# The first difference of the three-way bf16 split of q and k: from ScalarE's copy and GpSimd to VectorE, read from PSUM

**Trace summary.** One profiled execution on the slowest core, in us unless ns is written; L12 is line 12 of the kernel. 1 busy time (PEld: TensorE's weight loads), 2 busy tenths in 40 slices (PEclk: granted clock), 3 DMA queues, 4 the chain that ended last, 5 costly groups with the idle time before them and its releaser, 6 DMA issues.

```text
span 956.4 us, 25087 instructions; the slowest of 8 cores (949.9 to 956.4 us)
## 1 busy us (share of the span) xinstructions
PE 862.2 (90%) x9992; PEld 608.6 (64%) x9992; DVE 562.8 (59%) x1625; ACT 517.1 (54%) x814; POOL 290.5 (30%) x355
## 2 busy tenths in 40 slices
PE   6976676999999999899999999999999998988896
PEld 2432555787786558787875467787855587777443
DVE  2443223766663677776645687767546767656256
ACT  2432135666645566666654666676465666654442
POOL 0002002454420244544311354545112443532011
PEclk9995577999999999999999999999999999999899
DMA  5793104424320033333400224242200424240000
GB/s 134 186 301 108 33 6 121 114 78 116 79 69 2 16 100 85 97 95 78 122 2 1 74 64 127 76 115 71 66 1 16 110 75 114 78 116 13 1 0 11
DMA packets 70795, 73.35 MB, mean 77 GB/s; under 512 B 8199, under 2 KB 67607, under 8 KB 70423
## 3 DMA queue, kind: packets, MB, share of 16 engines
q1 hardware_dynamic: 70391, 71.61, 28.4%
q10 hardware_dynamic: 288, 0.14, 0.1%
HBM read 16.45 MB, written 0.99 MB: 18 GB/s over the span
## 4 chain that ended last, share of the span: by engine, by line
PE 70%; DVE 10%; SPq 9%; issue 5%; ACT 3%; DMA 2%; POOL 1%; POOLq 0%; DVEq 0%; ACTq 0%
PE psum L732 11%; PE psum L783 10%; PE psum L487 8%; PE psum L515 6%; PE psum L404 6%; PE psum L439 6%; SPq L347 5%; PE psum L454 5%; PE psum L466 5%; DVE z_tok L1081 4%; PE psum L496 3%; SPq L360 3%; DVE neg_max L1092 2%; PE psum L528 2%; PE psum L562 2%
## 5 line engine op out<-in xcount | busy, mean ns | idle before, releaser
L821 ACT ACTIVATE probs<-psum 121x968 f32<-121x968 f32 x144 | 141.2, 981 | 145.6 <-PE psum L466 145.4
L1092 DVE TENSOR_REDUCE neg_max<-psum 121x8 bf16<-121x968 f32 x144 | 167.4, 1162 | 54.5 <-PE psum L439 33.4
L1390 POOL TENSOR_TENSOR rstd<-veps,minus_half 121x4 f32<-121x4 f32 x64 | 64.6, 1009 | 295.3 <-DVE veps L1076 295.3
L1004 ACT ACTIVATE h1T<-psum,ecols 128x484 f32<-128x484 f32 x128 | 84.1, 664 | 88.6 <-PE psum L732 84.2
L732 PE MATMUL psum<-x1T,w 128*128 128x484 f32 x256 | 125.4, 580 | 0.0
L783 PE MATMUL psum<-h1T,w 128*128 128x484 f32 x256 | 123.6, 569 | 0.0
L439 PEld LDWEIGHTS psum<-k_stack,q_stack 96*121 96x121 bf16 (+1 forms) x1152 | 83.3, 139 | 56.0 <-issue 26.6
L439 PE MATMUL psum<-k_stack,q_stack 96*121 96x121 bf16 (+1 forms) x1152 | 92.7, 225 | 27.2 <-DVE neg_max L1092 12.9
L454 PE MATMUL psum<-q_stack,k_stack 96*121 96x121 bf16 (+1 forms) x1152 | 90.1, 222 | 1.6 <-ACT probs L821 1.1
L487 PE MATMUL psum<-probs,v_one 121*32 121x121 f32 x2304 | 90.1, 274 | 0.9 <-issue 0.3
L466 PE MATMUL psum<-ident_b,neg_max 121*121 121x121 bf16 x1152 | 89.1, 221 | 0.4 <-DVE neg_max L1092 0.4
(11 more groups left out here) (141 smaller groups left out, 1340.9 us busy)
## 6 DMA issues: line engine op xcount, KB each, us to landing
q_stack<-q_part SPq DMA_DIRECT2D x216, 121.0 KB, 2.4
k_stack<-k_part SPq DMA_DIRECT2D x216, 121.0 KB, 2.4
x1T<-in_x SPq DMA_DIRECT2D x16, 468.8 KB, 4.8
w<-in_w SPq DMA_DIRECT2D x2, 2048.0 KB, 15.3
out<-acc SPq DMA_DIRECT2D x3, 242.0 KB
wo<-in_wo SPq DMA_DIRECT2D x1, 512.0 KB, 5.4
bo_rows<-in_bo_rows SPq DMA_DIRECT2D x1, 512.0 KB, 7.0
wq<-in_wq SPq DMA_DIRECT2D x1, 512.0 KB, 6.0
```

What stands on the lines that cost most here:

```text
L821: act.activation(probs[b % 2][0:T, :].rearrange("p (a c) -> p a c", a=2), psum[0:T, 2:4, 0:C], ACT.Exp, scale=MLA_SCALE if unit == 0 else ...
L1004: act.activation(h1T[:, c * C:(c + 1) * C], bank(c), ACT.Gelu, bias=ecol(f"bf1_{c}", e)).then_inc(gelu1_done.sem, 1)
L1092: dve.tensor_reduce(neg_max[b % 2][0:T, :].rearrange("p (a h) -> p a h", a=2), psum[0:T, 0:2, 0:C].rearrange("p a (h k) -> p a h k", h=HG) ...
L1390: pool.tensor_tensor(dst[0:T, 0:m], src[0:T, 0:m], minus_half[0:T, 0:m], ALU.pow).then_inc(rstd_sig.sem, 1)
```

**Starting point.**

- time, median of 3 runs: 967.49 us (966.53 to 969.47)
- profiled execution, its own time: 958.22 us
- its span, slowest core: 956.4 us (cores 949.9 to 956.4)
- TensorE matmul busy: 862.2 us, 90%
- VectorE busy: 562.8 us, 59%
- ScalarE busy: 517.1 us, 54%
- GpSimd busy: 290.5 us, 30%
- chain that ended last: TensorE 70%, VectorE 10%, DMA queue of SyncE 9%, issue 5%, ScalarE 3%
- granted TensorE clock, mean of the slowest core: 0.955

**Reference program.**

```python
h = tok(x)                                   # conv over 5 frames, relu, batch norm; (128, 121, 128)
h = h + mla(layernorm(h))                    # 8 heads of 16, causal
x = layernorm(h)
def expert(x, ...):                          # for each of the 8 experts
    q, k, v = split(x @ Wqkv.T + bqkv, 3)    # 8 heads of 16
    attn = softmax((q * scale) @ k.T)
    x = layernorm(x + (attn @ v) @ Wo.T + bo)
    h = gelu(x @ W1.T + bf1); h = gelu(h @ W2.T + bf2)
    return layernorm(x + h)
keys = x @ gate_Wk.T + gate_bk
probs = softmax(keys @ expert_queries.T * D ** -0.5)
gated = top-2 of probs, rescaled
h = h + sum over experts of gated * expert(x)
```

**Modification.** The copy of q and k into `left` on ScalarE is gone; VectorE computes `left = (PSUM + bias) - top` in one instruction, for all units. It needs the PSUM bank until then, so TensorE's waits before it writes such a bank again go from the top part (`q_top`, `k_top`) to the difference (`q_rest`, `k_rest`). The places in VectorE's list: in the attention, q's at the end of step 0's extra work and k's at the beginning of step 1's; in the MLP, after the addition of experts 3 to 6; at the start, q's and k's of each unit together.

```diff
-        def rest(eng, q, unit, side):
+        def rest(eng, q, unit, side, i):
-            top_, done, parts, left = ((q_top, q_rest, q_part, q_left), (k_top, k_rest, k_part, k_left))[side]
+            top_, done, parts, left, low_ = ((q_top, q_rest, q_part, q_left, q_low),
+                                             (k_top, k_rest, k_part, k_left, k_low))[side]
             eng.wait_ge(top_.sem, top_.at(q, unit + 1))
-            eng.tensor_tensor(left[:, :], left[:, :], parts[parity(unit)][0][:, :],
-                               ALU.subtract).then_inc(done.sem, 1)
+            eng.wait_ge(low_.sem, low_.at(q, unit))
+            eng.scalar_tensor_tensor(left[:, :], bank(i), qk_bias(unit, side), parts[parity(unit)][0][:, :], ALU.add,
+                                     ALU.subtract).then_inc(done.sem, 1)
...
@@ TensorE
-                pe.wait_ge(q_top.sem, q_top.at(0, 3))
-                pe.wait_ge(k_top.sem, k_top.at(0, 3))
+                pe.wait_ge(q_rest.sem, q_rest.at(0, 3))
+                pe.wait_ge(k_rest.sem, k_rest.at(0, 3))
...
-                            pe.wait_ge(q_top.sem, q_top.at(q, e + 4))
+                            pe.wait_ge(q_rest.sem, q_rest.at(q, e + 4))
...
-                            pe.wait_ge(k_top.sem, k_top.at(q, e + 4))
+                            pe.wait_ge(k_rest.sem, k_rest.at(q, e + 4))
...
-                        reader, k = {0: (h1_done, 1), 2: (xT_done, 1), 3: (q_top, 2), 4: (k_top, 2), 5: (q_top, 3),
-                                     6: (k_top, 3), 7: (v_out, 2)}[e]
+                        reader, k = {0: (h1_done, 1), 2: (xT_done, 1), 3: (q_rest, 2), 4: (k_rest, 2), 5: (q_rest, 3),
+                                     6: (k_rest, 3), 7: (v_out, 2)}[e]
...
@@ ScalarE, top
                 act.wait_ge(proj.sem, proj.at(q, unit + 1))
-                act.wait_ge(low.sem, low.at(q, unit))
-                act.activation(left[:, :], bank(i), ACT.Identity, bias=qk_bias(unit, side))
                 act.wait_ge(arrived[par].sem, arrived[par].at(q, stack_count(unit) - stacking))
                 act.activation(parts[par][0][:, :], bank(i), ACT.Identity,
                                bias=qk_bias(unit, side)).then_inc(done.sem, 1)
...
@@ VectorE, start
-                rest(dve, 0, 0, 1)
+                rest(dve, 0, 0, 0, 5)
+                rest(dve, 0, 0, 1, 7)
                 low(dve, 0, 0, 1)
...
                 for unit in (1, 2):
-                    rest(dve, 0, unit, 1)
+                    for side in range(2):
+                        rest(dve, 0, unit, side, ((6, 7), (4, 6))[unit - 1][side])
                     low(dve, 0, unit, 1)
                     if unit == 1:
                         row_max(0, 1, 0, G)
...
@@ VectorE, attention
                 def more(e, b):
+                    after = (q, e + 3) if e + 2 < E else (n, 0)
+                    split = e + 2 < E or ahead and e + 2 == E
+                    if split and b == 1:
+                        rest(dve, *after, 1, 5)
...
+                    if split and b == 0:
+                        rest(dve, *after, 0, 4)
...
@@ VectorE, MLP
                     dve.tensor_tensor(yT[e % 2][:, :], y2[:, :], x1T[:, e * C:(e + 1) * C],
                                       ALU.add).then_inc(y_done.sem, 1)
+                    if ahead and 3 <= e < 7:
+                        rest(dve, n, *((1, 0), (1, 1), (2, 0), (2, 1))[e - 3], 7 - e % 2)
...
@@ GpSimd
-                    if split and b == 0:
-                        rest(pool, *after, 0)
-                        rest(pool, *after, 1)
...
-                    if ahead and e > 2 and e < 7:
-                        rest(pool, n, *((1, 0), (1, 1), (2, 0), (2, 1))[e - 3])
```

More of the change, by code:

```diff
@@ L575, in a_v @@
             def a_v(n):
-                pe.wait_ge(q_top.sem, q_top.at(n, 1))
+                pe.wait_ge(q_rest.sem, q_rest.at(n, 1))
                 for b in range(G):
@@ L619, in first @@
                 proj_q(0, 1, 4)
-                pe.wait_ge(q_top.sem, q_top.at(0, 2))
+                pe.wait_ge(q_rest.sem, q_rest.at(0, 2))
                 proj_k(0, 1, 6)
                 score_max(0, 1, 0, G)
-                pe.wait_ge(q_top.sem, q_top.at(0, 3))
-                pe.wait_ge(k_top.sem, k_top.at(0, 3))
+                pe.wait_ge(q_rest.sem, q_rest.at(0, 3))
+                pe.wait_ge(k_rest.sem, k_rest.at(0, 3))
             def turn(q, ahead):
@@ L691, in more @@
                         if e + 2 < E:
-                            pe.wait_ge(k_top.sem, k_top.at(q, e + 4))
+                            pe.wait_ge(k_rest.sem, k_rest.at(q, e + 4))
                         elif ahead:
-                            pe.wait_ge(k_top.sem, k_top.at(n, 1))
+                            pe.wait_ge(k_rest.sem, k_rest.at(n, 1))
                         pe.wait_ge(x1T_done.sem, x1T_done.at(q, e - 1))
@@ L838, in top @@
                 par = parity(unit)
-                proj, done, parts, left, low, arrived = ((q_proj, q_top, q_part, q_left, q_low, q_in),
-                                                         (k_proj, k_top, k_part, k_left, k_low, k_in))[side]
+                proj, done, parts, arrived = ((q_proj, q_top, q_part, q_in), (k_proj, k_top, k_part, k_in))[side]
                 act.wait_ge(proj.sem, proj.at(q, unit + 1))
-                act.wait_ge(low.sem, low.at(q, unit))
-                act.activation(left[:, :], bank(i), ACT.Identity, bias=qk_bias(unit, side))
                 act.wait_ge(arrived[par].sem, arrived[par].at(q, stack_count(unit) - stacking))
@@ L1407, in first @@
                     ahead_power(0, k)
-                rest(pool, 0, 0, 0)
                 low(pool, 0, 0, 0)
@@ L1412, in first @@
                 for unit in (1, 2):
-                    rest(pool, 0, unit, 0)
                     low(pool, 0, unit, 0)
```

**After the run.** Change in run time: +0.42%.

The changed kernel takes 970.63 us (median of 20 runs) where the kernel before takes 966.02 us (20 runs on the same chip): ratio 1.0042, 95% interval 1.0031 to 1.0054, about 4.1 us slower. The ratio is taken over the runs in which no die was held back, the medians over all twenty; so the medians differ by 4.6 us and not by 4.1.

What follows compares the result with a forecast made beforehand. TensorE was taken as the bound (busy 90% of the span). Terms 2.0 + 2.6 - 1.8 gave about 2.8 us of loss, less a little for shared waits, taken as 1.5 to 2: 969.0 us, range 964.5 to 974.5.

Steps and rivals of the forecast that it cites:

- within 0.3%: Whole kernel: no measurable change in time, predicted at 969.0 us; chance 0.50.
- Slower by over 0.3%: Whole kernel: the change makes it slower by more than 0.3%; chance 0.33, against 0.17 for faster by over 0.3%.
- 2.6 us for four operations at the start: Start: second score matmuls wait for four unit 2 operations behind the first row maximum, some 0.65 us each; 2.6 us lost.
- 0.65 us in each of three turns, 2.0 us: Expert MLP: TensorE's transposes also wait for unit 2's k subtraction behind VectorE's addition; 0.65 us per turn, 2.0 us lost.
- the credit of 1.8 us at the start: Start: split and stacking DMA chain begins 0.67 us earlier for units 0 and 1, losing perhaps 1.8 us in all.
- a little for shared waits: Deduction from the summed loss of about 2.8 us, for shared waits; 1.5 to 2 us was taken.
- That the attention neither gains nor loses: Attention: VectorE's added q and k operations fit into 2.3 us of slack before TensorE needs the row maximum; counted zero.
- The strongest alternative: Attention: VectorE's order makes row maxima late in all 27 units, 0.65 us on each path; 18 us, 985 us.

**Why the prediction was nearly right, and the one term that failed.**

**What made the kernel slower.** Two places, not the 41 us of work that VectorE took over. (a) At the start, both differences of unit 2's q and k stand in VectorE's list behind the first row maximum of expert 0, and TensorE may not go on to the second score matmuls before them: those started 2.41 us after the first ones before the change, and 4.8 us after it. (b) At the end of each turn's MLPs, TensorE's transposes wait for the difference of k that VectorE takes right behind the addition that they need anyway: 10.24 us in place of 9.55 us, in three turns. With the row maximum moved behind the split, (a) fell to 2.36 us; with ScalarE's copy and GpSimd's subtraction put back for that one operation per turn, (b) fell to 9.55 us. With both, the cores whose mean granted clock was 0.955 or more took 954.3 +- 0.6 us, beside 955.0 +- 0.5 us of the kernel before. The sum of the parts, with a gain of 0.55 us at the start that is told below, is 2.4 + 3 x 0.69 - 0.55 = 3.9 us; measured were 4.1 us (ratio 1.0042, 1.0031 to 1.0054). The wait of (a) has an echo: to the first exponential of expert 0 the start is 1.9 us longer than before, to that of expert 4 it is 2.2 us longer (92.9 for 90.6 us, means over 24 and 16 cores), and the granted clock is 0.5, which is 1.2 GHz, for 20.1 us of it in place of 18.1. With the row maximum moved both are gone (90.3 and 17.7 us).

**The time was forecast, the likeliest verdict not.** 969.0 us was predicted, with 964.5 to 974.5 as range and "within 0.3%" as the likeliest outcome; 970.63 us were measured, with a ratio of 1.0042, so 0.42% slower. Slower by over 0.3% had been given 0.33. That the two times lie only 1.6 us apart is in part luck: the forecast was 1.5 us of loss on top of the 967.49 us that three earlier runs of the kernel before had shown, and that kernel took 966.02 us here. The loss itself was 4.1 us, nearly three times the forecast.

**Both losses were sized right.** 2.6 us for four operations at the start: measured 2.4. 0.65 us in each of three turns, 2.0 us: measured 0.69, 2.07 in all, since the new operation takes 0.71 us.

**The step that failed is the credit of 1.8 us at the start**, with the further deduction "a little for shared waits", which rested on nothing. The prediction had the stacking DMAs that TensorE waits for begin 0.67 us earlier for units 0 and 1, and called that perhaps 1.8 us in all; twice 0.67 us is 1.34 us, and the rest was given no source. Measured:

- Unit 1: from ScalarE's copy of x to the first score matmuls, 13.49 us before and 12.94 us after, a gain of 0.55 us. On ScalarE the copy to SBUF started at 138.94 and the next instruction at 139.50 (core 7 of the kernel before), so that a copy shown as 0.67 us held up its successor by 0.56 us only. The price of this instruction in its chain was the distance to the next start, not its length.

```profile
138.94 0.67 ACT L843 ACTIVATE q_left<-psum,ecols 128x484 f32<-128x484 f32 x1 [2.07 <-PE psum L515]
139.50 0.66 ACT L847 ACTIVATE q_part<-psum,ecols 128x484 bf16<-128x484 f32 x1
```

- Unit 0: nothing that shows. From ScalarE's last relu of the convolution to the first exponential it is 50.57 us before and 50.53 us in the changed kernel's second run, as means of eight cores that scatter between 49.7 and 51.3 us; so the means alone would not exclude a few tenths, but the waits tell why there is nothing to gain. TensorE waits there for other DMAs, those of the rotary parts, which start behind TensorE's own rotary projections and VectorE's rotation; the split is done long before. On core 5 of the changed kernel (timeline, start and length in us, then the idle time and its releaser):

```profile
95.20 0.55 SPq L349 DMA_DIRECT2D k_stack<-k_part  x1
...
98.61 2.03 SPq L362 DMA_DIRECT2D q_stack<-r_part  x3
...
106.04 0.61 SPq L362 DMA_DIRECT2D k_stack<-r_part  x1
108.31 1.06 PE L441 MATMUL psum<-k_stack,q_stack 108*121 108x121 bf16 x8 [4.89 <-DMA k_stack<-r_part]
```

The split's last DMA starts at 95.20, the rotary part's last at 106.04. A shorter split moves nothing here. The trace before the change names the same releaser there (core 5), so this could have been read from it:

```profile
110.50 1.05 PE L439 MATMUL psum<-k_stack,q_stack 108*121 108x121 bf16 x8 [5.82 <-DMA k_stack<-r_part]
```

With 0.55 us in place of 1.8 us, the prediction's own terms give 2.6 + 2.0 - 0.55 = 4.05 us, beside the 4.1 us measured.

**That the attention neither gains nor loses was right.** Seven units of a turn take 110.51 us before and after. The row maximum that the new operation makes late still ends 1.7 us before TensorE's next score matmuls in the unit shown, and 0.9 us or more before them in every later unit on every core; and ScalarE's and GpSimd's savings are off the path: ScalarE's exponentials wait for TensorE for 159 us instead of 142 (means over eight cores). The strongest alternative, one late operation on the path of every one of 27 units (18 us), didn't happen. There are steps whose row maximum has no slack: after the start TensorE waits for one some 30 times per core. But the new operations stand directly ahead of none of those, and the waits come to 12.2 us before the change and 12.1 us after it.

**What stays open.** The whole-kernel ratios of the kernels with one place or both put right are too wide to show 2 us each; their verdict rests on the stretches and on the cores with a mean granted clock of 0.955 or more. Whether 66 moved operations bring a few tenths of a microsecond is not settled: 954.3 +- 0.6 and 955.0 +- 0.5 us overlap, and the attention of the last turn, 115.7 us before, takes 115.5 us in the changed kernel but 115.9 us with both places put right (medians of eight cores).

A third place was not tested. At the end of the second turn's attention TensorE waits, on some cores, some 2 to 3 us for the DMA that stacks k of the next turn's first unit, and on most of these the granted clock then stands at 0.5 for 3.4 or 6.8 us; that turn's attention is some 2 to 5 us longer there. At the same point on core 1, the kernel before and then the changed kernel, run again:

```profile
474.95 0.64 PE L439 MATMUL psum<-k_stack,q_stack 108*121 108x121 bf16 x8 [0.35 <-DVE neg_max L1092]
```

```profile
476.64 0.63 PE L441 MATMUL psum<-k_stack,q_stack 108*121 108x121 bf16 x8 [2.06 <-DMA k_stack<-k_part]
```

The wait is over 1.8 us on 5 of 16 cores in two profiles of the kernel before, and on 11 of 16 in two of the changed kernel. Whether the change brings it is not shown: with both places put right it is there on 6 of 8 cores, and that kernel is no slower than the kernel before.

**What to carry to other kernels.**

Taking work off two engines that wait for a third gave nothing here; what counted was what the engine that took it over had next in its list, and who waited for that. When an operation moves into another engine's list, look at the places where that list is short of slack (the start, the stage's last item), and put it ahead of whatever that engine will wait long for: here two operations that had stood behind a 5 us wait of VectorE, put ahead of it by moving one line, were worth 2.5 us at the start. Count a removed instruction at the distance between starts, and only where the wait that ends last hangs on it.

**What the runs showed of the hardware that was not expected.**

GpSimd's subtraction had slowed VectorE once in each of three turns. Four VectorE operations on three SBUF tiles (`acc`, the first rows of a turn) took 1.99 us where GpSimd's `rest` ran beside them, and 1.14 us without it; in the changed kernel the same four take 1.14 us there. First the kernel before, core 5 (timeline), then the changed kernel, core 5:

```profile
354.05 1.14 DVE L1346 SCALAR_TENSOR_TENSOR acc<-s_tok,rg,acc 121x128 f32<-121x128 f32 x4
...
358.87 1.10 POOL L297 TENSOR_TENSOR k_left<-k_left,k_part 128x484 f32<-128x484 f32 x1
...
358.92 1.99 DVE L1346 SCALAR_TENSOR_TENSOR acc<-s_tok,rg,acc 121x128 f32<-121x128 f32 x4
```

```profile
359.41 1.14 DVE L1352 SCALAR_TENSOR_TENSOR acc<-s_tok,rg,acc 121x128 f32<-121x128 f32 x4
```

Over all 128 of these operations the longest was 1,205 ns before and 353 ns after, at the same median (347 and 346 ns). The Trainium skill's page "SBUF — State Buffer", section "Who interferes with whom", says that a VectorE instruction with two SBUF inputs contends with a GpSimd instruction that reads SBUF, through ports that they share under an exclusive lock. The trace agrees: the first of the four starts 0.05 us after GpSimd's subtraction, and the four take 0.85 us longer. The 0.85 us lay in slack: on core 5 the exponentials just before, during and after it start 4.84 and 4.23 us apart in both kernels.

GpSimd's other work still does this to VectorE: of the 32 operations `rg` (121x4, two SBUF tiles, 0.17 us as a rule) 9 take up to 1.06 us on every core, before the change and after it.

The new operation, with the bias, one input from PSUM and one bf16 input from SBUF, takes 0.71 us where the subtraction of two SBUF tiles took 0.65 us.
